# Bringing the stations of a pair closer together in an edge-attention kernel, and moving a one-hot from ScalarE to VectorE

## The chip, the cores and the metric

The kernel runs on one core of a Trainium2 chip. The metric is the device time of one execution in microseconds (us); lower is better. A core has five engines with instruction queues of their own: PE (TensorE, matmuls), DVE (VectorE), ACT (ScalarE), POOL (GpSimd) and SP (SyncE, which here only issues transfers). Each works through its queue in order; they meet by semaphores.

## The reference, cut to what matters

One graph-attention layer on 50000 nodes of 96 features (`D`), with 25000 edges sorted by `dst`; 8 heads of 12.

```python
h = jnp.maximum(_layernorm(x, axis=-1), 0.0)
Q_h = (h @ Wq + bq); K_h = (h @ Wk + bk); V_h = (h @ Wv + bv)   # each as (N, 8, 12)
E = (edge_attr @ We + be)
score = K_h[src] * Q_h[dst] / sqrt(12) * E
score = exp(clip(score.sum(-1, keepdims=True), -5.0, 5.0))
wV = segment_sum(V_h[src] * score, dst, N)
Z = segment_sum(score, dst, N)
out = x + wV / (Z + 1e-06)
```

## The kernel before

The edges are cut into 196 tiles of 128. A **pair** is one tile from the first half of the list and one from the second; there are 98 pairs (`PR`). For each pair POOL gathers the 128 source rows and the 128 destination rows of `x` for both tiles by four indirect transfers (L308), into a ring of 14 slots. Layer norm, projections, scores and messages are then made for the gathered rows alone. Since edges are sorted by destination, the sums of a tile go to a window of 384 consecutive nodes (`W`, three blocks of 128): a one-hot of 128 x 384 (edge against node of the window) is multiplied with the messages in `sums` (PE), and a `carry` matmul adds what the tile before left open. Then the window is divided by `Z`, added to the rows of `x` (`xw`, fetched by SP five pairs ahead) and stored by SP.

A pair passes stations, and each engine works at several pairs in one step `i` of a loop, in an order written out by hand. On VectorE one step is the function `work(i)`. In it, for pair `i`: `times_q` (L541), `times_e` (L546), `head_sums` (L551), `clips` (L558), the first one-hot `hot` and `carry` (`onehots`, L570 and L571); for pair `i-1`: `messages` (L562); for pair `i-2`: `z_inverse` (L579), `means` (L583), `finish` (L590); for pair `i+5`: `moments`, four `bn_stats` (L494). The rest of the norm is done once for two pairs, on tiles of 8 columns: `halves` and `spreads` (five small operations, L502 to L511), then, after ScalarE has made `rst0` by Ln and Exp (L318, L321), `newton0`, `newton1`, `newton2` and `shifts` (L517 to L535), spread among the other operations.

ScalarE makes in a step: `z_up` (L368), `turn` (the transposed rows out of PSUM, L339), the second one-hot `hot1` by two activations on 384 columns (`onehots1`, L358 and L362), `queries` (L345), `scores` (L350), `relu` (four, L330) and for two pairs at once `spread`. PE makes `transposes(i+2)`, `project(i+1)`, `sums(i-1)`. The last pair's `sums` takes six one-hots `hotf` (L574), made one per step in steps 1 to 6, in 36 instructions (L424).

`sums` has one accumulator `acc`. Pair j's `sums` waits for its messages, its one-hots and for `finish(j-1)` (semaphore `rows_ok`), and `z_inverse(j)` waits, through `z_up(j)`, for `sums(j)`.

Of the kernel before, what the change touches and what calls it, by code (L numbers as in the profile page):

```python
# [5 lines left out]
def gnn_edge_attention(nc, x, src, dst, edge_attr, wq, bq, wk, bk, we, be, wv, bv, out):  # L6
# [12 lines left out]
    P = 128  # L19
# [26 lines left out]
    with ctx:  # L46
# [28 lines left out]

        stats = sb("stats", [P, 2, 8, 6])
        msum = sb("msum", [P, 2, 8])
        mdif = sb("mdif", [P, 2, 8])
        mdif2 = sb("mdif2", [P, 2, 8])
        m2 = sb("m2", [P, 2, 8])  # L80
        dvar = sb("dvar", [P, 2, 8])
        lnv = sb("lnv", [P, 2, 8])
        rst0 = sb("rst0", [P, 2, 8])
        nwt = sb("nwt", [P, 2, 2, 8])
        rstd = sb("rstd", [P, 2, 8])
        nmr = sb("nmr", [P, 2, 8])
# [8 lines left out]
        hot = sb("hot", [P, 2, W])  # L95
        hot1 = sb("hot1", [P, 3, W])
        gap1 = sb("gap1", [P, 2, W])
        ndrel = sb("ndrel", [P, TILES])
# [51 lines left out]
        mdif_ok = sem("mdif_ok")  # L150
        m2_ok = sem("m2_ok")
# [19 lines left out]
        drel_ok = sem("drel_ok")  # L171
        gap1_ok = sem("gap1_ok")
        onehot1_ok = sem("onehot1_ok")
# [26 lines left out]

        def group(stage, j):

            if 0 <= j < PR and j % 2 == 0:
                stage(j // 2)
# [8 lines left out]
        def _(sp):  # L213
# [52 lines left out]
            for j in range(PR):  # L266
                at(fetch, j + AHEAD)
                if j % EL == EL - 4 and (j + 11) // EL < LAPS:
                    edges((j + 11) // EL)
                store(j, 0)  # L270
                store(j, 1)
# [42 lines left out]
        def _(act):  # L314
            def spread(g):
                b = g % 2
                act.wait_ge(stat_ok, g + 1)
                nc.scalar.activation(lnv[:, b, :], dvar[:, b, :], ACT.Ln, bias=eps[:, :],  # L318
                                     scale=1.0 / D).then_inc(ln_ok, 1)
                act.wait_ge(ln_ok, g + 1)  # L320
                nc.scalar.activation(rst0[:, b, :], lnv[:, b, :], ACT.Exp, scale=-0.5).then_inc(rst0_ok, 1)  # L321

            def relu(j, half):
                b = j // 2 % 2
                if half == 0:
                    act.wait_ge(norm_ok, j // 2 + 1)
                    need(act, turned, j - 1)
                for k in range(2):
                    n = 4 * (j % 2) + 2 * half + k
                    last = nc.scalar.activation(hb[:, j % 2, 2 * half + k, :], (xs, xd)[half][:, j % RING, k, :],  # L330
                                                ACT.Relu, bias=nmr[:, b, n:n + 1], scale=rstd[:, b, n:n + 1])
                if half == 1:
                    last.then_inc(h_ok, 1)
# [18 lines left out]
            def onehots1(j):  # L352

                if j == 0:
                    act.wait_ge(drel_ok, 1)
                if j == PR - 1:
                    return
                nc.scalar.activation(gap1[:, j % 2, :], woff[:, :], ACT.Abs,  # L358
                                     bias=ndrel[:, 2 * j + 1:2 * j + 2]).then_inc(gap1_ok, 1)
                act.wait_ge(gap1_ok, j + 1)  # L360
                need(act, acc_ok, j - 2)
                nc.scalar.activation(hot1[:, j % 3, :], gap1[:, j % 2, :], ACT.Relu, bias=1.0,  # L362
                                     scale=-1.0).then_inc(onehot1_ok, 1)

# [11 lines left out]
            for i in range(-4, PR + 2):  # L376
                at(z_up, i - 2)
                at(turn, i + 2)
                at(onehots1, i + 1)
                at(queries, i + 1)  # L380
                at(scores, i)
                at(lambda j: relu(j, 0), i + 3)
                at(lambda j: relu(j, 1), i + 3)
                group(spread, i + 4)

        @block.tensor
        def _(pe):
# [22 lines left out]
            def sums(j):  # L410
                b = j % 2
                pe.wait_ge(msg_ok, j + 1)
                if j < PR - 1:
                    pe.wait_ge(onehot_ok, j + 1)
                    pe.wait_ge(onehot1_ok, j + 1)
                else:
                    pe.wait_ge(last_ok, 1)
                need(pe, rows_ok, j)
                for k in range(2):
                    for s in range(S):  # L420
                        to = acc[:, S * k + s, :]
                        if j == PR - 1:
                            for n, t in enumerate(LAST[k]):
                                last = nc.tensor.matmul(to, hotf[:, 3 * k + n, s * P:(s + 1) * P], msgs[:, t, :],  # L424
                                                        start=n == 0, stop=n == 2)
                            continue
                        goes_on = s == 0 and j > 0
                        which = hot[:, b, :] if k == 0 else hot1[:, j % 3, :]
                        last = nc.tensor.matmul(to, which[:, s * P:(s + 1) * P], msgs[:, 2 * j + k, :],  # L429
                                                start=True, stop=not goes_on)  # L430
# [18 lines left out]
            for i in range(-2, PR + 1):  # L449
                at(transposes, i + 2)  # L450
                at(project, i + 1)
                at(sums, i - 1)
# [20 lines left out]
        def _(dve):  # L473
# [14 lines left out]
            def moments(j, half):  # L488
                b = j // 2 % 2
# [3 lines left out]
                for k in range(2):  # L493
                    last = V.bn_stats(stats[:, b, 4 * (j % 2) + 2 * half + k, :], part[:, j % RING, k, :])  # L494
# [3 lines left out]
            def halves(g):  # L498

                b = g % 2  # L500
                dve.wait_ge(stat_s, 2 * g + 2)
                V.tensor_tensor(mdif[:, b, :], stats[:, b, :, 1], stats[:, b, :, 4], ALU.subtract).then_inc(mdif_ok, 1)  # L502
                V.tensor_tensor(msum[:, b, :], stats[:, b, :, 1], stats[:, b, :, 4], ALU.add)
                V.tensor_tensor(m2[:, b, :], stats[:, b, :, 2], stats[:, b, :, 5], ALU.add)
                dve.wait_ge(mdif_ok, g + 1)
                V.tensor_tensor(mdif2[:, b, :], mdif[:, b, :], mdif[:, b, :], ALU.mult).then_inc(m2_ok, 1)

            def spreads(g):
                b = g % 2
                dve.wait_ge(m2_ok, g + 1)  # L510
                V.scalar_tensor_tensor(dvar[:, b, :], mdif2[:, b, :], 0.25 * D, m2[:, b, :],  # L511
                                       ALU.mult, ALU.add).then_inc(stat_ok, 1)

            def newton0(g):
                b = g % 2
                dve.wait_ge(rst0_ok, g + 1)
                V.scalar_tensor_tensor(nwt[:, b, 0, :], dvar[:, b, :], D * EPS, rst0[:, b, :],  # L517
                                       ALU.add, ALU.mult).then_inc(nw0, 1)

            def newton1(g):  # L520
                b = g % 2
                dve.wait_ge(nw0, g + 1)
                V.scalar_tensor_tensor(nwt[:, b, 1, :], nwt[:, b, 0, :], -0.5 / D, rst0[:, b, :],
                                       ALU.mult, ALU.mult).then_inc(nw1, 1)

            def newton2(g):
                b = g % 2
                dve.wait_ge(nw1, g + 1)
# [3 lines left out]
            def shifts(g):  # L532
                b = g % 2
                dve.wait_ge(rstd_ok, g + 1)
                V.scalar_tensor_tensor(nmr[:, b, :], msum[:, b, :], -0.5, rstd[:, b, :],  # L535
# [29 lines left out]
            def onehots(j):  # L565
                b = j % 2
                if j == PR - 1:
                    return
                need(dve, acc_ok, j - 1)
                V.tensor_scalar(hot[:, b, :], woff[:, :], drel[:, 2 * j:2 * j + 1], None, ALU.is_equal)  # L570
                V.tensor_copy(carry[:, b, :, 0], tail[:, 2 * j:2 * j + 2]).then_inc(onehot_ok, 1)  # L571
# [20 lines left out]
            def work(i):  # L592
                at(times_q, i)
                at(messages, i - 1)
                group(newton0, i + 3)
                at(z_inverse, i - 2)
                at(times_e, i)
                at(means, i - 2)
                group(newton1, i + 3)
                at(finish, i - 2)  # L600
                at(head_sums, i)
                group(newton2, i + 3)
                at(clips, i)
# [52 lines left out]
            V.tensor_tensor(ndrel[:, :], base[:, :], dcol[:, :], ALU.subtract).then_inc(drel_ok, 1)  # L656
# [23 lines left out]
            for i in range(-5, 0):  # L680
                work(i)
                if i == -5:
                    dve.wait_ge(viol_sum, 1)
                    V.tensor_copy(bad[:, :], ps[:, 7, 0:1]).then_inc(prep, 1)
            for i in range(PR + 2):
# [60 lines left out]
```

## Time and profile before

| | |
|---|---|
| time, median of 3 runs | 540.98 us (538.93 to 541.73) |
| the profiled execution: its time | 542.78 us |
| its span, first to last instruction | 541.0 us |
| busy: PE, DVE, ACT, POOL | 456.2, 462.2, 398.4, 374.7 us |
| mean granted TensorE clock | 0.973 of full |

The busy shares are means over the whole span. DVE and PE are busy for more than 8 tenths of it, POOL for 7 tenths, at an even rate until it stops with the last gather; time in which POOL prepares its next instruction isn't counted as busy. Matmul and other durations overlap: an instruction on DVE can start before the one ahead of it has ended, so a sum of durations is not a time.

### The profile page before, as it was taken

What the parts mean: (1) busy time and instruction counts of PE and PEld (TensorE: products, weight loads), DVE (VectorE), ACT (ScalarE), POOL (GpSimd) and SP (SyncE); (2) the same over time, 40 slices, a digit from 0 to 9 for tenths busy, and PEclk for the clock granted to TensorE, in tenths of its full rate; (3) what the DMA queues carried; (4) which work ended last, traced back from release to release, by engine and by line L of the source; (5) the groups of instructions that cost most, each with busy time, mean ns of one, the idle gap of its engine ahead of it and who ended that gap; (6) DMA issues with size and microseconds to landing.
All of it is one profiled execution on the core that took longest, in us unless ns stands there. A gap on an engine that the chain in (4) does not pass through costs nothing.

```text
span 541.0 us, 12786 instructions
## 1 busy us (share of the span) xinstructions
PE 456.2 (84%) x3356; PEld 421.5 (78%) x3356; DVE 462.2 (85%) x1869; ACT 398.4 (74%) x1077; POOL 374.7 (69%) x403
## 2 busy tenths in 40 slices
PE   1279998988989988989989798999898898999954
PEld 0269888888878877878888698888887887888854
DVE  6556999999988988988999779999998997999761
ACT  0367888887877887877888768888888886888710
POOL 6777777777777777777777777777777777775000
PEclk9999999999999999999999979999999998999986
DMA  4733765758557576675575745756757566665311
GB/s 103 185 77 84 217 165 162 221 156 208 170 151 213 159 188 166 171 198 155 168 213 161 208 126 165 214 169 165 211 162 211 152 166 179 170 164 155 107 56 33
DMA packets 96586, 87.90 MB, mean 162 GB/s; under 512 B 39676, under 2 KB 90242, under 8 KB 96514
## 3 DMA queue, kind: packets, MB, share of 16 engines
q1 hardware_dynamic: 83106, 67.78, 43.2%
q0 software_dynamic: 12544, 19.29, 15.5%
q8 instruction: 28, 0.46, 0.4%
q14 instruction: 44, 0.36, 0.2%
q10 hardware_dynamic: 864, 0.00, 0.1%
HBM read 58.12 MB, written 28.90 MB: 161 GB/s over the span
## 4 chain that ended last, share of the span: by engine, by line
POOL 44%; issue 17%; DVE 17%; PE 12%; ACT 6%; DMA 3%; SPq 1%; POOLq 0%; ACTq 0%
POOL xs L308 22%; POOL xd L308 22%; PE ps L429 4%; DVE ps L583 3%; DVE xw L590 3%; ACT hb L330 3%; PE ps L406 3%; DMA xd<-in_x_dram,idx 2%; PE ps L397 2%; DVE zinv L579 2%; DVE stats L494 2%; PE ps L424 1%; PE ps L432 1%; DVE ssum L551 1%; DVE hot L570 1%
## 5 line engine op out<-in xcount | busy, mean ns | idle before, releaser
L308 POOL DMA_INDIRECT xd<-in_x_dram,idx x196 | 187.1, 955 | 59.7 <-issue 59.7
L308 POOL DMA_INDIRECT xs<-in_x_dram,idx x196 | 185.8, 948 | 60.6 <-issue 57.0
L429 PE MATMUL ps<-msgs,hot 128*128 128x104 f32 x1164 | 187.4, 285 | 33.7 <-DVE xw L590 28.8
L429 PEld LDWEIGHTS ps<-msgs,hot 128*128 128x128 f32 x1164 | 157.8, 197 | 46.4 <-issue 46.4
L406 PE MATMUL ps<-w_all,tT 97*128 97x96 f32 (+1 forms) x1176 | 173.4, 299 | 9.9 <-DVE msgs L562 9.7
L406 PEld LDWEIGHTS ps<-w_all,tT 97*128 97x128 f32 x1176 | 165.5, 197 | 14.3 <-issue 12.4
L339 ACT ACTIVATE tT<-ps 96x768 f32<-96x768 f32 x98 | 78.9, 805 | 47.4 <-PE ps L397 46.5
L397 PE MATMUL ps<-ident,hb 128*96 128x128 f32 x392 | 76.8, 292 | 16.7 <-ACT hb L330 11.2
L330 ACT ACTIVATE hb<-xs,nmr,rstd 128x96 f32<-128x96 f32 x196 | 79.5, 453 | 0.8 <-DVE nmr L535 0.8
L330 ACT ACTIVATE hb<-xd,nmr,rstd 128x96 f32<-128x96 f32 x196 | 79.5, 453 | 0.0
L590 DVE TENSOR_TENSOR xw<-ps,xw 128x576 f32<-128x576 f32 x98 | 74.2, 758 | 1.8
L432 PE MATMUL ps<-msgs,carry 128*128 128x104 f32 x384 | 75.8, 280 | 0.0
L583 DVE TENSOR_TENSOR ps<-ps,zinv 128x576 f32<-128x576 f32 x98 | 73.8, 753 | 0.1
L579 DVE RECIPROCAL zinv<-zeps 128x48 f32<-128x48 f32 x98 | 44.3, 452 | 31.0 <-ACT zeps L368 30.1
L397 PEld LDWEIGHTS ps<-ident,hb 128*96 128x96 f32 x392 | 42.2, 131 | 33.1 <-ACT hb L330 27.9
L432 PEld LDWEIGHTS ps<-msgs,carry 128*128 128x128 f32 x384 | 59.6, 196 | 0.0
L494 DVE BATCH_NORM_STATS2 stats<-xs 128x6 f32<-128x96 f32 x196 | 40.5, 249 | 22.0 <-DMA xd<-in_x_dram,idx 21.6
L358 ACT ACTIVATE gap<-woff,ndrel 128x384 f32<-128x384 f32 x97 | 58.5, 603 | 0.0
L397 PE MATMUL ps<-ident,ea 128*96 128x128 f32 x196 | 55.1, 281 | 0.0
L362 ACT ACTIVATE hot<-gap 128x384 f32<-128x384 f32 x97 | 50.7, 523 | 3.1
L570 DVE TENSOR_SCALAR hot<-woff,drel 128x384 f32<-128x384 f32 x97 | 42.3, 436 | 0.0
L494 DVE BATCH_NORM_STATS2 stats<-xd 128x6 f32<-128x96 f32 x196 | 39.4, 243 | 0.0
(89 smaller groups left out, 399.0 us busy)
## 6 DMA issues: line engine op xcount, KB each, us to landing
xw<-in_x_dram SPq DMA_DIRECT2D x196, 144.0 KB
out_dram<-xw SPq DMA_DIRECT2D x196, 144.0 KB
ea<-in_edge_attr_dram SPq DMA_DIRECT2D x27, 336.0 KB
xs<-in_x_dram,idx POOLq DMA_INDIRECT x196
xd<-in_x_dram,idx POOLq DMA_INDIRECT x196
ea<-in_edge_attr_dram SPq DMA_DIRECT2D x1, 288.0 KB
erow<-in_src_dram SPq DMA_DIRECT2D x1, 49.0 KB
erow<-in_dst_dram SPq DMA_DIRECT2D x1, 49.0 KB
```

The costliest lines, as they stand in the source:

```text
L308: nc.gpsimd.indirect_dma_start(into[:, j % RING, k, :], None, x[:, :], bass.IndirectOffsetOnAxis(ap=which, axis=0),).then_inc(gathered[j % ...
L330: last = nc.scalar.activation(hb[:, j % 2, 2 * half + k, :], (xs, xd)[half][:, j % RING, k, :], ACT.Relu, bias=nmr[:, b, n:n + 1], scale=r ...
L339: nc.scalar.activation(tT[0:D, b, :, :], ps[0:D, 0:2, 0:3 * P], ACT.Copy).then_inc(t_ok, 1)
L358: nc.scalar.activation(gap1[:, j % 2, :], woff[:, :], ACT.Abs, bias=ndrel[:, 2 * j + 1:2 * j + 2]).then_inc(gap1_ok, 1)
L397: last = nc.tensor.transpose(ps[0:D, k, part * P:(part + 1) * P], what, ident[:, :])
L406: last = nc.tensor.matmul(ps[:, 2 + 2 * b + k, lo:hi], tT[:, b, k, part * P:(part + 1) * P], w_all[:, lo:hi], start=True, stop=True)
L429: last = nc.tensor.matmul(to, which[:, s * P:(s + 1) * P], msgs[:, 2 * j + k, :], start=True, stop=not goes_on)
L432: last = nc.tensor.matmul(to, carry[:, b, k, :], msgs[:, 2 * j - 2 + k, :], start=False, stop=True)
L494: last = V.bn_stats(stats[:, b, 4 * (j % 2) + 2 * half + k, :], part[:, j % RING, k, :])
L579: V.reciprocal(zinv[:, :, :], zeps[:, :, :]).then_inc(zinv_ok, 1)
L583: V.tensor_tensor(by_head(acc[:, :, 0:D]), by_head(acc[:, :, 0:D]), wide(zinv[:, :, :]), ALU.mult).then_inc(mean_ok, 1)
L590: V.tensor_tensor(slot, acc[:, :, 0:D], slot, ALU.add).then_inc(rows_ok, 1)
```

## The change

The stations are put closer together. VectorE's step now holds, for pair `i`, everything from `times_q` to `messages`; `z_inverse`, `means` and `finish` for pair `i-1`; `moments` for pair `i+3`. PE's step is `project(i+1)`, `transposes(i+2)`, `sums(i)`. The norm is done for every pair by itself, on 4 columns: four `bn_aggr` give mean and variance, in place of the five small operations for two pairs, and the four Newton operations follow in the same step. Both one-hots are made by VectorE (one operation each), and ScalarE's two activations for the second one are gone, with the tile `ndrel`. The copy into `carry` has a semaphore of its own.

```diff
@@ scalar @@
-            for i in range(-4, PR + 2):
-                at(z_up, i - 2)
-                at(turn, i + 2)
-                at(onehots1, i + 1)
+            for i in range(-3, PR + 1):
+                at(z_up, i - 1)
+                at(lambda j: relu(j, 0), i + 2)
+                at(lambda j: relu(j, 1), i + 2)
                 at(queries, i + 1)
                 at(scores, i)
-                at(lambda j: relu(j, 0), i + 3)
-                at(lambda j: relu(j, 1), i + 3)
-                group(spread, i + 4)
+                at(turn, i + 2)
+                at(spread, i + 3)
@@ tensor @@
-            for i in range(-2, PR + 1):
+            for i in range(-2, PR):
+                at(project, i + 1)
                 at(transposes, i + 2)
-                at(project, i + 1)
-                at(sums, i - 1)
+                at(sums, i)
@@ vector @@
+            def spreads(j):
+                b = j % 2
+                dve.wait_ge(stat_s, j + 1)
+                for k in range(4):
+                    last = V.bn_aggr(mv[:, b, k, :], stats[:, b, k, :])
+                last.then_inc(stat_ok, 1)
+
-            def onehots(j):
+            def onehots(j, k):
                 b = j % 2
                 if j == PR - 1:
                     return
+                V.tensor_scalar(hot[:, b, k, :], woff[:, :], drel[:, 2 * j + k:2 * j + k + 1], None,
+                                ALU.is_equal).then_inc(onehot_ok, 1)
+
+            def carries(j):
                 need(dve, acc_ok, j - 1)
-                V.tensor_scalar(hot[:, b, :], woff[:, :], drel[:, 2 * j:2 * j + 1], None, ALU.is_equal)
-                V.tensor_copy(carry[:, b, :, 0], tail[:, 2 * j:2 * j + 2]).then_inc(onehot_ok, 1)
+                V.tensor_copy(carry[:, j % 2, :, 0], tail[:, 2 * j:2 * j + 2]).then_inc(carry_ok, 1)
@@ work(i) @@
                 at(times_q, i)
-                at(messages, i - 1)
-                group(newton0, i + 3)
-                at(z_inverse, i - 2)
+                at(carries, i + 1)
                 at(times_e, i)
-                at(means, i - 2)
-                group(newton1, i + 3)
-                at(finish, i - 2)
+                at(z_inverse, i - 1)
                 at(head_sums, i)
-                group(newton2, i + 3)
+                at(means, i - 1)
                 at(clips, i)
-                group(shifts, i + 3)
-                at(onehots, i)
-                at(lambda j: moments(j, 0), i + 5)
-                at(lambda j: moments(j, 1), i + 5)
-                group(halves, i + 4)
-                group(spreads, i + 4)
+                at(finish, i - 1)
+                at(messages, i)
+                at(lambda j: moments(j, 0), i + 3)
+                at(lambda j: moments(j, 1), i + 3)
+                at(spreads, i + 3)
+                at(lambda j: onehots(j, 0), i + 1)
+                at(newton0, i + 3)
+                at(lambda j: onehots(j, 1), i + 1)
+                for stage in (newton1, newton2, shifts):
+                    at(stage, i + 3)
```

## Rows read from the trace of the kernel before

**Rows 1.** The page, busy us (share of the span) and instructions of each engine.
```profile
PE 456.2 (84%) x3356; PEld 421.5 (78%) x3356; DVE 462.2 (85%) x1869; ACT 398.4 (74%) x1077; POOL 374.7 (69%) x403
```

**Rows 2.** Waits: engine, line, waited for: us in total, times, longest us.
```profile
POOL xd L308 <- issue: 59.7, 196, 0.3
...
DVE zinv L579 <- ACT zeps L368: 30.1, 38, 7.7
...
DVE stats L494 <- DMA xd<-in_x_dram,idx: 21.6, 18, 5.0
```

**Rows 3.** Chain of work that ended last, 494 to 541 us: start us, us, what.
```profile
494.90 3.52 DMA xd<-in_x_dram,idx
498.44 0.75 DVE stats L494 x4
...
526.16 7.24 PE ps L424 x36
...
534.96 0.76 DVE xw L590
```

**Rows 4.** Timeline of DVE, one step: start us, us, engine, line, operation, tiles.
```profile
254.57 0.34 DVE L541 TENSOR_TENSOR kq<-ps,qs 128x192 f32<-128x192 f32 x1
254.83 0.34 DVE L562 TENSOR_TENSOR msgs<-ps,msgs 128x192 f32<-128x192 f32 x1
...
255.28 0.45 DVE L579 RECIPROCAL zinv<-zeps 128x48 f32<-128x48 f32 x1
...
255.65 0.30 DVE L546 TENSOR_TENSOR kqe<-ps,kq 128x192 f32<-128x192 f32 x1
...
255.86 0.75 DVE L583 TENSOR_TENSOR ps<-ps,zinv 128x576 f32<-128x576 f32 x1
...
256.64 0.76 DVE L590 TENSOR_TENSOR xw<-ps,xw 128x576 f32<-128x576 f32 x1
...
257.32 0.34 DVE L551 TENSOR_REDUCE ssum<-kqe 128x16 f32<-128x192 f32 x1
...
257.70 0.18 DVE L558 TENSOR_SCALAR clip<-ssum 128x16 f32<-128x16 f32 x1
...
257.78 0.43 DVE L570 TENSOR_SCALAR hot<-woff,drel 128x384 f32<-128x384 f32 x1
...
258.13 0.16 DVE L571 COPY carry<-tail 128x2 f32<-128x2 f32 x1
258.20 0.40 DVE L494 BATCH_NORM_STATS2 stats<-xs 128x6 f32<-128x96 f32 x2
...
258.95 0.17 DVE L502 TENSOR_TENSOR mdif<-stats 128x8 f32<-128x8 f32 x1
...
259.46 0.17 DVE L511 SCALAR_TENSOR_TENSOR dvar<-mdif,m 128x8 f32<-128x8 f32 x1
...
259.54 0.35 DVE L541 TENSOR_TENSOR kq<-ps,qs 128x192 f32<-128x192 f32 x1
```

**Rows 5.** The same timeline: the way of a norm from DVE over ACT back.
```profile
259.66 0.30 ACT L318 ACTIVATE lnv<-dvar,eps 128x8 f32<-128x8 f32 x1
...
260.24 0.17 DVE L517 SCALAR_TENSOR_TENSOR nwt<-dvar,rst 128x8 f32<-128x8 f32 x1
```

**Rows 6.** The same timeline: the first and the last matmuls of one `sums`, and a `relu`.
```profile
257.55 0.44 PE L429 MATMUL ps<-msgs,hot 128*128 128x104 f32 x2
...
258.03 0.82 ACT L330 ACTIVATE hb<-xs,nmr,rstd 128x96 f32<-128x96 f32 x2
...
258.94 0.61 PE L429 MATMUL ps<-msgs,hot 128*128 128x104 f32 x4
```

**Rows 7.** Timeline of DVE at the start: `times_q` of pair 0.
```profile
30.85 0.34 DVE L541 TENSOR_TENSOR kq<-ps,qs 128x192 f32<-128x192 f32 x1
```

**Rows 8.** Stretches: us, busy us of PE, PEld, DVE, ACT, POOL, PEclk, DMA share, GB/s.
```profile
304.00:310.60 6.60, 4.53 (x36) 3.97 (x34) 4.16 (x18) 3.90 (x11) 4.78 (x6) 1.00 0.94 257
310.60:317.40 6.80, 6.51 (x29) 6.54 (x30) 4.51 (x19) 3.87 (x11) 5.27 (x6) 0.50 0.48 126
```

More of the change, by code:

```diff
@@ L73, in gnn_edge_attention @@
         xw = sb("xw", [P, XW, 2, S * D])
[L76 to L86, printed above, removed]
+        stats = sb("stats", [P, 2, 4, 6])
+        mv = sb("mv", [P, 2, 4, 2])
+        lnv = sb("lnv", [P, 2, 4])
+        rst0 = sb("rst0", [P, 2, 4])
+        nwt = sb("nwt", [P, 2, 2, 4])
+        rstd = sb("rstd", [P, 2, 4])
+        nmr = sb("nmr", [P, 2, 4])
         hb = sb("hb", [P, 2, 4, D])
@@ L94, in gnn_edge_attention @@
         msgs = sb("msgs", [P, TILES, C])
[L95 to L98, printed above, removed]
+        hot = sb("hot", [P, 2, 2, W])
         carry = sb("carry", [P, 2, 2, P])
@@ L149, in gnn_edge_attention @@
         stat_s = sem("stat_s")
-        mdif_ok = sem("mdif_ok")
-        m2_ok = sem("m2_ok")
         stat_ok = sem("stat_ok")
@@ L170, in gnn_edge_attention @@
         onehot_ok = sem("onehot_ok")
-        drel_ok = sem("drel_ok")
-        gap1_ok = sem("gap1_ok")
-        onehot1_ok = sem("onehot1_ok")
+        carry_ok = sem("carry_ok")
         last_ok = sem("last_ok")
@@ L199, in at @@
                 stage(j)
-        def group(stage, j):
-            if 0 <= j < PR and j % 2 == 0:
-                stage(j // 2)
         def window(a, start):
@@ L267, in _ @@
                 at(fetch, j + AHEAD)
-                if j % EL == EL - 4 and (j + 11) // EL < LAPS:
-                    edges((j + 11) // EL)
+                if j % EL == EL - 3 and (j + 10) // EL < LAPS:
+                    edges((j + 10) // EL)
                 store(j, 0)
@@ L314, in _, with spread @@
         def _(act):
[L315 to L320, printed above, removed]
+            def spread(j):
+                b = j % 2
+                act.wait_ge(stat_ok, j + 1)
+                nc.scalar.activation(lnv[:, b, :], mv[:, b, :, 1], ACT.Ln, bias=eps[:, :]).then_inc(ln_ok, 1)
+                act.wait_ge(ln_ok, j + 1)
                 nc.scalar.activation(rst0[:, b, :], lnv[:, b, :], ACT.Exp, scale=-0.5).then_inc(rst0_ok, 1)
             def relu(j, half):
-                b = j // 2 % 2
+                b = j % 2
                 if half == 0:
-                    act.wait_ge(norm_ok, j // 2 + 1)
+                    act.wait_ge(norm_ok, j + 1)
                     need(act, turned, j - 1)
                 for k in range(2):
-                    n = 4 * (j % 2) + 2 * half + k
-                    last = nc.scalar.activation(hb[:, j % 2, 2 * half + k, :], (xs, xd)[half][:, j % RING, k, :],
-                                                ACT.Relu, bias=nmr[:, b, n:n + 1], scale=rstd[:, b, n:n + 1])
+                    last = nc.scalar.activation(hb[:, b, 2 * half + k, :], (xs, xd)[half][:, j % RING, k, :], ACT.Relu,
+                                                bias=nmr[:, b, 2 * half + k:2 * half + k + 1],
+                                                scale=rstd[:, b, 2 * half + k:2 * half + k + 1])
                 if half == 1:
@@ L350, in scores @@
                 nc.scalar.activation(msgs[:, 2 * j:2 * j + 2, D:C], clip[:, j % 2, :, :], ACT.Exp).then_inc(exp_ok, 1)
[L352 to L363, printed above, removed]
             def z_up(j):
@@ L413, in sums @@
                 if j < PR - 1:
-                    pe.wait_ge(onehot_ok, j + 1)
-                    pe.wait_ge(onehot1_ok, j + 1)
+                    pe.wait_ge(onehot_ok, 2 * j + 2)
+                    pe.wait_ge(carry_ok, j + 1)
                 else:
@@ L427, in sums @@
                         goes_on = s == 0 and j > 0
-                        which = hot[:, b, :] if k == 0 else hot1[:, j % 3, :]
-                        last = nc.tensor.matmul(to, which[:, s * P:(s + 1) * P], msgs[:, 2 * j + k, :],
+                        last = nc.tensor.matmul(to, hot[:, b, k, s * P:(s + 1) * P], msgs[:, 2 * j + k, :],
                                                 start=True, stop=not goes_on)
@@ L488, in moments @@
             def moments(j, half):
-                b = j // 2 % 2
+                b = j % 2
                 if half == 0:
@@ L492, in moments @@
                 part = (xs, xd)[half]
-                for k in range(2):
-                    last = V.bn_stats(stats[:, b, 4 * (j % 2) + 2 * half + k, :], part[:, j % RING, k, :])
+                V.bn_stats(stats[:, b, 2 * half, :], part[:, j % RING, 0, :])
+                last = V.bn_stats(stats[:, b, 2 * half + 1, :], part[:, j % RING, 1, :])
                 if half == 1:
                     last.then_inc(stat_s, 1)
[L498 to L517, printed above, removed]
+            def spreads(j):
+                b = j % 2
+                dve.wait_ge(stat_s, j + 1)
+                for k in range(4):
+                    last = V.bn_aggr(mv[:, b, k, :], stats[:, b, k, :])
+                last.then_inc(stat_ok, 1)
@@ L518, in newton0, with newton1 @@
+            def newton0(j):
+                b = j % 2
+                dve.wait_ge(rst0_ok, j + 1)
+                V.scalar_tensor_tensor(nwt[:, b, 0, :], mv[:, b, :, 1], eps[:, :], rst0[:, b, :],
                                        ALU.add, ALU.mult).then_inc(nw0, 1)
[L520 to L523, printed above, removed]
+            def newton1(j):
+                b = j % 2
+                dve.wait_ge(nw0, j + 1)
+                V.scalar_tensor_tensor(nwt[:, b, 1, :], nwt[:, b, 0, :], -0.5, rst0[:, b, :],
@@ L524, in newton1, with newton2, shifts @@
                                        ALU.mult, ALU.mult).then_inc(nw1, 1)
-            def newton2(g):
-                b = g % 2
-                dve.wait_ge(nw1, g + 1)
+            def newton2(j):
+                b = j % 2
+                dve.wait_ge(nw1, j + 1)
                 V.scalar_tensor_tensor(rstd[:, b, :], nwt[:, b, 1, :], 1.5, rst0[:, b, :],
                                        ALU.add, ALU.mult).then_inc(rstd_ok, 1)
[L532 to L535, printed above, removed]
+            def shifts(j):
+                b = j % 2
+                dve.wait_ge(rstd_ok, j + 1)
+                V.scalar_tensor_tensor(nmr[:, b, :], mv[:, b, :, 0], -1.0, rstd[:, b, :],
@@ L655, in _ @@
             V.tensor_tensor(drel[:, :], dcol[:, :], base[:, :], ALU.subtract)
-            V.tensor_tensor(ndrel[:, :], base[:, :], dcol[:, :], ALU.subtract).then_inc(drel_ok, 1)
             V.tensor_tensor(tail[:, 2:TILES], dcol[:, 0:TILES - 2], first[:, 2:TILES], ALU.is_equal)
@@ L678, in _ @@
             V.tensor_reduce(vsum[:, :], vio[:, :, :].rearrange("p a t -> p (a t)"), AX, ALU.max).then_inc(viol_in, 1)
-            for i in range(-5, 0):
+            for i in range(-3, 0):
                 work(i)
-                if i == -5:
+                if i == -3:
                     dve.wait_ge(viol_sum, 1)
                     V.tensor_copy(bad[:, :], ps[:, 7, 0:1]).then_inc(prep, 1)
-            for i in range(PR + 2):
+            for i in range(PR + 1):
                 work(i)
```

## The prediction

> **What bounds the kernel now.** I read the page first: DVE and PE are busy for 85% and 84% of the span, POOL for 69% [rows 1]. By shares one would look at DVE, but shares don't tell who waits for whom. So next the waits. POOL has 0.30 us of "issue" ahead of each gather into `xd` (59.7 us, 196 times [rows 2]), and I take the other half to be alike. A gather thus takes its busy 0.95 us (374.7 us over some 392 of them [rows 1]) and 0.30, together 1.25 us, and the four of a pair 5.0 us. 98 pairs at 5.0 us are 490 us, and the last gather starts at 494.90 [rows 3], so POOL paces itself from the first to the last and stands for nobody. DVE waits for gathers 18 times, 21.6 us in all [rows 2]: the compute side is at times ahead of POOL. At the end it isn't behind either: the last transfer lands at 498.42 and the last pair's `moments` start at 498.44 [rows 3]. So the kernel is POOL's 495 us, and a drain of 42.6 us from 498.4 to 541.0, through which the last pair passes seven more steps.
>
> What the compute side could do at best is close to that. In the timeline of one DVE step [rows 4] `times_q` starts at 254.57 and again at 259.54, 4.97 us later, with `z_inverse` held up by `sums` and `z_up` (38 such waits, 30.1 us [rows 2]). The margin between DVE's step and POOL's 5.0 us is what this change spends.
>
> **How DVE's rows add up.** In [rows 4] two rules can be read. An operation that needs nothing of the one ahead starts 0.08 us before that one ends: `messages` at 254.83 behind a `times_q` of 0.34 from 254.57; `head_sums` at 257.32 behind a `finish` that ends at 257.40. An operation that needs the result ahead of it starts 0.04 us after its end: `finish` at 256.64 behind `means` (ends 256.61), `clips` at 257.70 behind `head_sums` (ends 257.66). The step of the new order can be laid out with these two gaps and the durations of the rows.
>
> At one place the Trainium skill says otherwise: by "VectorE: DVE Perf Modes", section "The DRAIN you can't avoid", the next operation doesn't start until the pipe is empty. By that a new step would be the sum of full durations, some 6.8 us; the rows above show starts 0.08 us ahead of the end, and the sum goes by them.
>
> **The new step, laid out from 0.** `times_q` 0 (0.35). `carries` 0.27, hidden: `times_e` needs `times_q` and starts at 0.39 anyhow. `z_inverse` 0.61 (0.45). `head_sums` 0.98 (0.34). `means` 1.24 (0.75). `clips` 1.91. `finish` must wait for `means`: 2.03 (0.76). `messages` 2.71 (0.35). `moments` 2.98. `spreads` needs all four `bn_stats`: 3.74, as `mdif` before starts at 258.95, 0.75 us behind 258.20 [rows 4].
>
> Four `bn_aggr`: the trace doesn't show one. It reads 6 and writes 2 elements a partition. The nearest row is `dvar`, 8 elements: 0.17 us, the next start 0.08 later [rows 4]; the dearest near one is a `bn_stats` on 96 columns, two of which take 0.40 us (0.24 each and 0.16 apart, by the overlap of 0.08). Below stands zero. I take 0.085 apart and 0.17 long, since size sets it nearer to `dvar`; 0.16 apart and 0.25 long is the upper end. So `spreads` takes 3.74 to 4.08, its last ends at 4.17 (upper end: 4.38 and 4.47).
>
> First one-hot: 4.08, 0.35 to the next start (257.78 to 258.13 [rows 4], of which I take 0.33, as its mean duration is a little under that row's). DVE is free at 4.41. Now `newton0` needs `rst0`. In [rows 5] `dvar` ends at 259.63, Ln starts 259.66, and `newton0` at 260.24: 0.61 us from the end of the statistic to `newton0`, with ACT idle. So `newton0` can start at 4.17 + 0.61 = 4.78: DVE stands for 0.37 us in each step. Before, `newton0` stood a whole block of other work behind `spreads`; now only one one-hot is between them. Behind it on DVE are the second one-hot, the rest of the norm and the next pair's `times_q`, so this wait is on the path. Second one-hot 4.87, `newton1` 5.20, `newton2` 5.40 and `shifts` 5.60 (0.165 + 0.04 each), next `times_q` 5.68. **Period 5.67 us.** Against before, by pair: the second one-hot +0.33, four `bn_aggr` for half of five small operations about nothing, the Newton chain once per pair and closely spaced (three dependent gaps) +0.4, the `rst0` wait +0.37, less the waits for `z_inverse`.
>
> **Is anyone else later?** PE has 456.2 us in 98 pairs, 4.66 us [rows 1]; it isn't. The accumulator loop: `messages` ends at 3.06, `sums` starts 0.15 us behind its releaser (`finish` ends at 257.40 [rows 4], `sums` starts at 257.55) and takes 2.0 us (to 259.55 [rows 6]), so ends at 5.2, before the next step's `carries` (5.67 + 0.27) needs it. The loop itself is 0.15 + 2.0, `z_up` 0.25 (what 533.40 to 535.72 [rows 3] leaves besides `z_inverse`, `means`, `finish` and their gaps) and `z_inverse` to the end of `messages` 2.45: 4.9 us. At a period of 5.67 it has 0.8 us in hand, and the new semaphore of `carries` costs nothing; it would be the bound if DVE's own step fell under 4.9. ACT: `relu` of a pair is four at 0.36 apart (two end within 0.82 [rows 6]), from 0.12 to 1.65, then `queries`, then `scores` when `clips` ends at 2.08; the exponent is there by 2.35, ahead of `messages` at 2.71. ACT loses two activations; nobody here waits for it but at `rst0`, so I cost that at nothing. POOL asks for a slot 13 pairs behind `relu`, and its 5.0 us now run ahead and stop at the ring's end: 0.67 us a pair in hand. The fetches of SP hang on `finish`, five pairs ahead as before, and nothing in their order moves but `edges`, by one step.
>
> **The sum.** Start: `times_q(0)` is at 30.85 before [rows 7]; there is less ahead of it now (`newton` follows at once, `ndrel` is gone) but `newton0(2)` stands before it: 29 us. From there 95 steps with `moments`: 95 x 5.67 = 538.7. The six `hotf`, hidden in gather waits before, 6 x 0.33 = 2.0. That is step 95 at 569.7. Steps 95 and 96 have no norm; the accumulator loop sets 4.9 each: 579.5. `messages(97)` ends 3.06 later, PE starts 0.15 behind: 582.7. The last `sums` 7.24 and `z_up` to `finish` 2.3 (533.40 to 535.72 [rows 3]): 592.2. To the end of the span 5.3, as from 535.72 to 541.0: 597.5. The profiled execution lies 1.8 us above its span, and the median as much below that: **597.5 us, 10% slower.** The two steps fewer in the drain are in this sum; they are worth some 10 us if POOL bounds, and nothing where DVE does.
>
> **Rivals.**
> (a) The `rst0` wait is hidden, or dependent gaps are shorter: period 5.3, 29 + 503.5 + 2 + 27.8 = 562. For it: it is DVE's bare issue time. Against: the 0.61 us stand in the row. 0.12.
> (b) `bn_aggr` at its upper end: period 5.67 + 0.30 = 5.97, 626 us. Each 0.1 us is 9.5 us. 0.14.
> (c) The TensorE clock. It fell to half (310.6 to 317.4) after a stretch in which PE was busy 4.53 of 6.60 us [rows 8]; in the new step PE has some 1.0 us of gaps in 5.67. A fall costs a step up to 1 us; in every third step that is 32 us: 630. Against: that is 18% of the time against 31% in the stretch ahead of the fall. 0.07.
> (d) The other side: DVE keeps POOL's pace. Then the last `moments` is at 498.4 as before and the drain is four steps short of seven: rest of step 94 1.9, two at 4.9, then 3.2 + 7.24 + 2.3 + 5.3: 528 us. It decides if the period is under (541 - 597.5) / 95 below mine, at 5.08. That asks for `bn_aggr` at zero (0.34) and also most of the wait gone. 0.05.
> (e) The page's rule on the drain, as a mechanism of this kernel: a step of the full durations, 6.8 us or more, 705 us. The rows speak against it. 0.01.
> The forecast itself, periods of 5.45 to 5.85, 577 to 615: 0.61.
>
> **Numbers.** Likeliest 597.5. Range 566 to 628: the forecast, nearly all of (b), half of (c), and the upper part of (a). No change is what a measurement here tells to 0.5%, a period of 5.05 to 5.11; I give 0.02 to it, out of (a), 0.05 to faster, which is (d), and the rest to slower.
>
> **What the new profile would show.** `times_q` to `times_q` 5.67 us in the middle; DVE's waits led by `newton0` for `rst0`, some 95 times 0.37 = 35 us; no wait of `moments` for gathers but the first; POOL waiting for `hb` with waits over 0.3 us, or ending long before DVE; `bn_aggr` at 0.17 us; DVE busy about 500 us. I am wrong if `moments` still waits for DMA late in the run, if `z_inverse` or `carries` waits for `sums` in most steps (then PE's side is slower than laid out), or if the clock is often at half.

## The result, and the profile after

The changed kernel takes 595.78 us (median of 4 runs, 594.96 to 596.92) against 541.36 us before (4 runs): a ratio of 1.1014, interval 1.0973 to 1.1056. The forecast was 597.5.

The page of the changed kernel, busy us by engine. DVE is up from 462.2 to 528.0 us [rows 1], ACT down from 398.4 to 342.2; PE and POOL do the same work in a longer span.

```profile
PE 451.4 (76%) x3356; PEld 410.2 (69%) x3356; DVE 528.0 (89%) x2309; ACT 342.2 (58%) x981; POOL 374.5 (63%) x403
```

Its waits (engine, line, waited for: us in total, times, longest us). Against [rows 2], DVE's wait of `moments` for gathers is gone altogether, POOL is as before, and the first of DVE's waits is now `newton0` (L475) for `rst0`, once in nearly every step.

```profile
POOL xd L291 <- issue: 59.7, 196, 0.3
...
DVE nwt L475 <- ACT rst L303: 35.5, 97, 3.5
...
DVE zinv L540 <- ACT zeps L337: 6.3, 2, 4.6
...
DVE msgs L520 <- ACT msgs L332: 2.7, 3, 1.1
...
DVE carry L532 <- PE ps L396: 1.7, 3, 1.2
```

One step of its DVE (timeline: start us, us, engine, line, operation), to be held against [rows 4]. `times_q` (L499) comes again after 5.63 us, from 254.32 to 259.95, instead of 4.97. The only hole is the 0.30 us ahead of `newton0` at 259.01. Four `bn_aggr` (L469) fill 0.38 us, 0.157 each by their mean, so their starts lie about 0.075 apart. From there to the end of the step one sees the closely spaced chain: `newton1` 259.48, `newton2` 259.67, `shifts` 259.87, each starting when the one ahead has ended. From 85 us to step 95 every step takes 5.63 or 5.64 us; the nine ahead of that take 5.6 to 7.3.

```profile
254.32 0.35 DVE L499 TENSOR_TENSOR kq<-ps,qs 128x192 f32<-128x192 f32 x1
254.58 0.16 DVE L532 COPY carry<-tail 128x2 f32<-128x2 f32 x1
254.70 0.36 DVE L504 TENSOR_TENSOR kqe<-ps,kq 128x192 f32<-128x192 f32 x1
254.98 0.44 DVE L540 RECIPROCAL zinv<-zeps 128x48 f32<-128x48 f32 x1
255.34 0.29 DVE L509 TENSOR_REDUCE ssum<-kqe 128x16 f32<-128x192 f32 x1
255.55 0.75 DVE L544 TENSOR_TENSOR ps<-ps,zinv 128x576 f32<-128x576 f32 x1
256.21 0.40 DVE L516 TENSOR_SCALAR clip<-ssum 128x16 f32<-128x16 f32 x1
256.33 0.76 DVE L551 TENSOR_TENSOR xw<-ps,xw 128x576 f32<-128x576 f32 x1
257.01 0.34 DVE L520 TENSOR_TENSOR msgs<-ps,msgs 128x192 f32<-128x192 f32 x1
257.27 0.25 DVE L460 BATCH_NORM_STATS2 stats<-xs 128x6 f32<-128x96 f32 x1
...
258.03 0.38 DVE L469 BATCH_NORM_AGGREGATE mv<-stats 128x2 f32<-128x6 f32 x4
258.33 0.39 DVE L527 TENSOR_SCALAR hot<-woff,drel 128x384 f32<-128x384 f32 x1
259.01 0.22 DVE L475 SCALAR_TENSOR_TENSOR nwt<-mv,eps,rst 128x4 f32<-128x4 f32 x1 [0.30 <-ACT rst L303]
259.15 0.41 DVE L527 TENSOR_SCALAR hot<-woff,drel 128x384 f32<-128x384 f32 x1
259.48 0.15 DVE L481 SCALAR_TENSOR_TENSOR nwt<-nwt,rst 128x4 f32<-128x4 f32 x1
259.67 0.16 DVE L487 SCALAR_TENSOR_TENSOR rstd<-nwt,rst 128x4 f32<-128x4 f32 x1
259.87 0.16 DVE L493 SCALAR_TENSOR_TENSOR nmr<-mv,rstd 128x4 f32<-128x4 f32 x1
259.95 0.35 DVE L499 TENSOR_TENSOR kq<-ps,qs 128x192 f32<-128x192 f32 x1
```

The start and the end, from DVE's timeline and, for the end, the chain that ended last (start us, us, what). Step 0 begins at 29.51, step 95 at 569.78; the last `sums` takes 4.28 us, where it took 7.24 before [rows 3].

```profile
29.51 0.35 DVE L499 TENSOR_TENSOR kq<-ps,qs 128x192 f32<-128x192 f32 x1
...
569.78 0.35 DVE L499 TENSOR_TENSOR kq<-ps,qs 128x192 f32<-128x192 f32 x1
```

```profile
582.15 0.28 DVE msgs L520
582.43 0.04 issue
582.47 4.28 PE ps L392 x36
586.77 0.22 ACT zeps L337
...
588.31 0.76 DVE xw L551
```

POOL's gathers: durations in ns (min/median/max), first and last start in us. The last starts at 496.6, against 494.9 before, and `moments` for it is made in step 94, some 70 us later. POOL was ahead by the ring's slots and hardly felt it.

```profile
L291 POOL DMA_INDIRECT xd<-in_x_dram,idx x196: 940/944/1798, 5.2 to 496.6; - x196
```

### The profile page after: what moved, and what is told of

Read it like the earlier page. It is cut to its first block, busy times and chain, and to the rows that moved or that the text cites. A ratio compares the mean times of both kernels' runs of the same rounds, so it can differ in the third digit from the quotient of the medians.

```text
span 593.9 us, 13036 instructions
## 1 busy us (share of the span) xinstructions
PE 451.4 (76%) x3356; PEld 410.2 (69%) x3356; DVE 528.0 (89%) x2309; ACT 342.2 (58%) x981; POOL 374.5 (63%) x403
## 4 chain that ended last, share of the span: by engine, by line
DVE 72%; issue 11%; ACT 9%; PE 7%; SPq 1%; DMA 0%; ACTq 0%
DVE xw L551 10%; DVE mv L469 6%; DVE zinv L540 6%; DVE hot L527 5%; DVE stats L461 5%; DVE stats L460 5%; DVE kqe L504 5%; ACT lnv L301 5%; DVE msgs L520 4%; DVE kq L499 4%; DVE clip L516 4%; DVE nwt L475 3%; DVE ssum L509 3%; ACT rst L303 3%; DVE rstd L487 3%
## 5 line engine op out<-in xcount | busy, mean ns | idle before, releaser
L311 ACT ACTIVATE hb<-xs,nmr,rstd 128x96 f32<-128x96 f32 x196 | 80.7, 458 | 37.3 <-DVE nmr L493 35.4
L527 DVE TENSOR_SCALAR hot<-woff,drel 128x384 f32<-128x384 f32 x194 | 78.3, 404 | 0.0
L301 ACT ACTIVATE lnv<-mv,eps 128x4 f32<-128x4 f32 x98 | 29.1, 297 | 78.7 <-DVE mv L469 78.7
L337 ACT ACTIVATE zeps<-ps 128x48 f32<-128x48 f32 x98 | 20.7, 211 | 61.5 <-PE ps L396 54.9
L475 DVE SCALAR_TENSOR_TENSOR nwt<-mv,eps,rst 128x4 f32<-128x4 f32 x98 | 21.9, 223 | 35.7 <-ACT rst L303 35.5
L469 DVE BATCH_NORM_AGGREGATE mv<-stats 128x2 f32<-128x6 f32 x392 | 37.2, 157 | 3.3
```

Of the source, the lines that this page charges most:

```text
L311: last = nc.scalar.activation(hb[:, b, 2 * half + k, :], (xs, xd)[half][:, j % RING, k, :], ACT.Relu, bias=nmr[:, b, 2 * half + k:2 * half ...
L469: last = V.bn_aggr(mv[:, b, k, :], stats[:, b, k, :])
L527: V.tensor_scalar(hot[:, b, k, :], woff[:, :], drel[:, 2 * j + k:2 * j + k + 1], None, ALU.is_equal).then_inc(onehot_ok, 1)
```

## The experiments

The theory: before, POOL's gathers set 5.0 us a pair; now DVE's own step does, with 5.63, of which 0.3 is a wait for ScalarE. Rivals to it: the gathers or transfers still count; the loop over `sums` is the bound; each operation on DVE costs its issue time wherever it stands. Each run has its own runs of the kernel before on the same chip; medians of these were 541.7 to 542.8.

**Who is the bound: three gathers in place of four.** The same edit in both kernels:

```diff
                     for side, into in ((0, xs), (1, xd)):
+                        if j >= RING and k == 1 and side == 1:
+                            continue
```

> The kernel before, but from pair 14 on the fourth gather of each pair is left out (the destination rows of the second tile stay those of an earlier pair, so the output differs). POOL then needs 3.75 us a pair. If POOL's pace bounds the kernel before, the time falls until the compute side's own pace shows, 4.8 us a pair by the trace: 84 pairs by 0.2 us, less what is waited now, so about 525 to 532 us. If the compute side bounds it, the time stays at 541.

> The changed kernel, but from pair 14 on the fourth gather of each pair is left out (the output differs). If DVE's own step bounds the changed kernel, nothing moves: 595.8 us within 2. If the gathers or what they take from the other transfers still cost something, it falls by more than 5.

Before falls to 522.68 us, ratio 0.9646 (0.9602 to 0.9691). After stays: 595.65 us against 595.78. The output of both is wrong by what the gather leaves out, so only their times say something. Each chip's own runs of before give e2 a ratio of 1.0978 (1.0936 to 1.102) where the changed kernel has 1.1014, which can't be told apart. So POOL bounds the kernel before and not the changed one. In the kernel before without the fourth gather, POOL itself begins to wait for free slots; in its waits stands

```profile
POOL xs L310 <- ACT hb L332: 49.9, 41, 1.6
```

where before its gathers waited for next to nothing but their own issue [rows 2]: the compute side has become the slower. It is 20 us faster than its own runs of before, more than the 9 to 16 expected. In its middle two steps take 9.54 us (`times_q` starts at 356.29 and at 365.83), so the compute side's own pace is 4.77 us, and the one of before 5.0.

**The wait for `rst0`, and the one-hot.** First the order alone, then the second one-hot back on ScalarE (with the two activations of the kernel before, between `scores` and `turn`):

```diff
-                at(newton0, i + 3)
                 at(lambda j: onehots(j, 1), i + 1)
+                at(newton0, i + 3)
```

> The changed kernel with newton0 put behind the second one-hot instead of in front of it. By the theory that each step pays the wait for rst0 on DVE: the wait of 0.30 us goes, but the second one-hot no longer covers the 0.26 us between newton0 and newton1 (it covered 0.17 of them), so a step is 5.42 instead of 5.63: 0.21 x 95 = 20 us, 576 us. If the wait is idle time that something else (sums, ScalarE) would fill anyhow, it stays at 596.

```diff
@@ vector @@
-                at(lambda j: onehots(j, 1), i + 1)
@@ scalar @@
+                at(onehots1, i + 1)
                 at(turn, i + 2)
```

> The changed kernel with the second one-hot made by ScalarE again, by the two activations of the kernel before, between scores and turn. DVE loses 0.33 us of issue, but behind newton0 the dependent newton1 must now wait 0.26 us: 5.42 a step, 576 us, like e3. If ScalarE's 1.1 us more a pair come in the way of turn or of spread, less is won: 580 to 596. If every operation of DVE is worth its full 0.33 us, 565.

e3 takes 579.04 us (1.0683, 1.0635 to 1.0732), e4 577.64 us (1.0642, 1.0597 to 1.0687). Both are some 17 to 18 us below the changed kernel, near the 576 expected, and they agree with each other although one removes a wait of 0.3 us a step and the other an operation of 0.33. In e3's waits `newton0` waits three times, all ahead of 30 us, and its DVE runs without a hole from 32 us to the drain, a step in its middle taking 5.42 to 5.54 us:

```profile
DVE nwt L475 <- ACT rst L303: 7.0, 3, 3.5
```

This is how it looks in e4's DVE timeline: with the one-hot gone the hole ahead of `newton0` remains, and what the one-hot hid behind `newton0` comes out (255.49 to 255.75).

```profile
254.76 0.39 DVE L546 TENSOR_SCALAR hot<-woff,drel 128x384 f32<-128x384 f32 x1
255.49 0.22 DVE L494 SCALAR_TENSOR_TENSOR nwt<-mv,eps,rst 128x4 f32<-128x4 f32 x1 [0.34 <-ACT rst L308]
255.75 0.16 DVE L500 SCALAR_TENSOR_TENSOR nwt<-nwt,rst 128x4 f32<-128x4 f32 x1
```

The second one-hot is therefore worth 18 us where it stands, not 32, with ScalarE's two activations in its place. The rival "issue time anywhere" (565) is out.

**The one-hot alone, in the kernel before.**

```diff
                 V.tensor_scalar(hot[:, b, :], woff[:, :], drel[:, 2 * j:2 * j + 1], None, ALU.is_equal)
+                V.tensor_scalar(hot1[:, b, :], woff[:, :], drel[:, 2 * j + 1:2 * j + 2], None, ALU.is_equal)
@@ scalar @@
-                at(onehots1, i + 1)
```

> The kernel before with this part of the change alone: the second one-hot made by VectorE, beside the first. If each operation on DVE is worth its issue time wherever it stands, 97 x 0.33 = 32 us: 574. By the theory that it is the path that counts: there it stands in a stretch in which DVE later waits for z_inverse (0.3 to 0.7 us in every second step) and the gathers leave another 0.2 us a pair, so most is hidden: 541 to 548 us.

543.75 us, ratio 1.0022 (0.999 to 1.0054): no difference. The waits of DVE shrank to make room; against [rows 2] `z_inverse` waits 14.2 us instead of 30.1, and `moments` 9.3 instead of 21.6, 28 us less in all, for 97 operations of 0.33. Two things limit what this says. The edit also takes the two activations off ScalarE, and only the sum of both is measured. And two steps take 10.04 us there (`times_q` starts at 246.36 and at 256.40), 5.02 each: the one-hot uses up the margin between 4.77 (e1) and POOL's 5.0, it isn't free for DVE.

```profile
DVE zinv L578 <- ACT zeps L368: 14.2, 7, 7.8
DVE stats L492 <- DMA xd<-in_x_dram,idx: 9.3, 5, 4.3
```

**The price of `bn_aggr`.** Four more, ahead of the four that count:

```diff
+                for k in range(4):
+                    V.bn_aggr(spare[:, b, k, :], stats[:, b, k, :])
                 for k in range(4):
                     last = V.bn_aggr(mv[:, b, k, :], stats[:, b, k, :])
```

> The changed kernel with four more bn_aggr per pair, into a tile that nobody reads, ahead of the four that count. If one costs the 0.075 us that lie between their starts, each step is 0.30 us longer: 595.8 + 28 = 624. If DVE had slack in a step, less; if a bn_aggr blocked DVE for its whole 0.157 us, 655.

635.88 us (1.1745, 1.1693 to 1.1797), 40 us more than the changed kernel where 28 were expected. In DVE's timeline a step at full clock takes 5.90 us, from 247.89 to 253.79, which is 0.27 more for four. But the mean granted clock is 0.931 against 0.983: at half clock for (1 - 0.931) x 2 x 631 = 87 us instead of 20. One such stretch, in PE's and DVE's timelines: `sums` slows from 256.88 on, `carries` waits for it, and the step from 259.73 takes 7.58 us.

```profile
255.49 0.43 PE L366 MATMUL ps<-ident,hb 128*96 128x128 f32 x2 [0.94 <-ACT hb L312]
...
256.88 0.76 PE L397 MATMUL ps<-msgs,hot 128*128 128x104 f32 x2 [0.52 <-DVE msgs L523]
```

```profile
247.89 0.35 DVE L502 TENSOR_TENSOR kq<-ps,qs 128x192 f32<-128x192 f32 x1
...
253.79 0.35 DVE L502 TENSOR_TENSOR kq<-ps,qs 128x192 f32<-128x192 f32 x1
...
259.73 0.35 DVE L502 TENSOR_TENSOR kq<-ps,qs 128x192 f32<-128x192 f32 x1
...
260.66 0.17 DVE L535 COPY carry<-tail 128x2 f32<-128x2 f32 x1 [0.58 <-PE ps L397]
```

The stretches of the same run (us; busy us of PE, PEld, DVE, ACT, POOL; PEclk; DMA share; GB/s): PE works without a gap at half clock.

```profile
257.00:260.70 3.70, 3.70 (x17) 3.70 (x18) 2.72 (x19) 0.74 (x4) 2.79 (x4) 0.50 0.61 175
```

So four `bn_aggr` more cost 0.27 us in line, 0.07 each, some 26 us in 95 steps, and the other 14 us go with the clock; that they come from the clock alone I infer from these waits and did not isolate.

**The norm one step further away.** `moments` and `spreads` for pair i+4, the Newton operations for i+3 among the operations of the next step, ScalarE's order fitted to it, and PE's `transposes(i+2)` ahead of `project(i+1)` again. e8 also has e4's edit, with the first activation ahead of `turn` and the second behind it:

```diff
                 at(times_q, i)
+                at(newton0, i + 3)
                 at(carries, i + 1)
                 at(times_e, i)
+                at(newton1, i + 3)
                 at(z_inverse, i - 1)
+                at(newton2, i + 3)
                 at(head_sums, i)
+                at(shifts, i + 3)
...
-                at(lambda j: moments(j, 0), i + 3)
+                at(lambda j: moments(j, 0), i + 4)
...
@@ scalar, its order after z_up @@
+                at(turn, i + 2)
                 at(scores, i)
+                at(lambda j: relu(j, 0), i + 3)
+                at(queries, i + 1)
+                at(lambda j: relu(j, 1), i + 3)
+                at(spread, i + 4)
```

> The changed kernel with its norm one step further from its use: moments and bn_aggr for pair i+4, Ln and Exp behind them, and the Newton operations for pair i+3 spread among the next step's operations; ScalarE's and PE's orders fitted to that, both one-hots still on DVE. By the theory (the 0.30 us wait and the closely spaced dependent operations are the cost, not the one-hot), a step is 5.03 us, as laid out with the same gaps; POOL needs 5.0. With two steps fewer in the drain: 536 to 540 us. If the count of DVE's operations is the cost, it stays near 5.6 us a step, 590.

> As e7, with the second one-hot on ScalarE, its two activations set apart in ScalarE's order. DVE's step is then 4.7 us, the loop over sums 4.9, POOL's gathers 5.0 bound: last gather as before, and a drain two steps shorter than before: 531 to 536 us.

e7 takes 542.70 us (1.0032, 0.9992 to 1.0071): with the same operations on DVE, both one-hots and all `bn_aggr` among them, nearly all of the 54 us lost are back. Its step is 5.08 us (`means` at 250.39 and at 255.47), a little over the 5.03 laid out, and the time is 3 us above the 536 to 540 expected.

```profile
250.39 0.76 DVE L544 TENSOR_TENSOR ps<-ps,zinv 128x576 f32<-128x576 f32 x1
...
255.47 0.76 DVE L544 TENSOR_TENSOR ps<-ps,zinv 128x576 f32<-128x576 f32 x1
```

e7 changes ScalarE's and PE's orders too. But in e3 DVE had no hole left to fill, so that a faster ScalarE or PE could have won nothing there; what e7 wins over e3, 36 us, must come from DVE's order.

e8, with one operation less on DVE, is no faster: 543.90 us. That expectation missed. Its DVE timeline shows why:

```profile
251.33 0.22 DVE L499 SCALAR_TENSOR_TENSOR nwt<-mv,eps,rst 128x4 f32<-128x4 f32 x1
251.79 0.17 DVE L556 COPY carry<-tail 128x2 f32<-128x2 f32 x1 [0.24 <-PE ps L420]
251.87 0.35 DVE L528 TENSOR_TENSOR kqe<-ps,kq 128x192 f32<-128x192 f32 x1
```

DVE stands at `carries` until `sums` is done, and makes `times_e`, which doesn't need `sums`, only then: it has moved into the loop `sums`, `z_inverse`, `means`, `finish`, `messages`, `sums`, of 5.12 us (`sums` starts at 249.72 and 254.84).

**Shortening that loop.** e12 moves `times_e` and one Newton operation ahead of the wait:

```diff
-                at(carries, i + 1)
                 at(times_e, i)
                 at(newton1, i + 3)
                 at(z_inverse, i - 1)
+                at(carries, i + 1)
```

e9 to e11 instead put all the work on the window of pair i-1 behind `messages(i)`. Against e7's and e8's order on DVE (e10 and e11 without the last line, the one-hot being on ScalarE):

```diff
-                at(carries, i + 1)
...
-                at(z_inverse, i - 1)
...
-                at(shifts, i + 3)
-                at(means, i - 1)
                 at(clips, i)
-                at(finish, i - 1)
-                at(messages, i)
                 at(lambda j: moments(j, 0), i + 4)
                 at(lambda j: moments(j, 1), i + 4)
+                at(shifts, i + 3)
                 at(spreads, i + 4)
+                at(messages, i)
+                at(z_inverse, i - 1)
                 at(lambda j: onehots(j, 0), i + 1)
+                at(means, i - 1)
+                at(carries, i + 1)
+                at(finish, i - 1)
                 at(lambda j: onehots(j, 1), i + 1)
```

PE's order there is `project(i+1)`, `transposes(i+2)`, `sums(i)` as in the changed kernel; ScalarE's is `scores(i)`, the first `relu` half of i+3, `z_up(i-1)`, and the rest behind it; in e9 the second `relu` half follows at once, in e10 it comes later. e11 changes ScalarE's order in e10 alone:

```diff
                 at(scores, i)
-                at(lambda j: relu(j, 0), i + 3)
+                at(lambda j: relu(j, 1), i + 2)
+                at(onehots1, i)
                 at(z_up, i - 1)
+                at(spread, i + 4)
                 at(gaps1, i + 1)
-                at(onehots1, i + 1)
-                at(spread, i + 4)
                 at(queries, i + 1)
-                at(lambda j: relu(j, 1), i + 3)
+                at(lambda j: relu(j, 0), i + 3)
                 at(turn, i + 2)
```

> As e7, but in DVE's step the work on the window of pair i-1 (z_inverse, means, finish) stands behind messages(i), with the first one-hot and the copy into carry in its gaps. The loop over sums is then sums 2.0 + z_up and z_inverse 0.8 + one-hot 0.3 + means 0.8 + finish 0.8 = 4.7 instead of 5.1, and DVE's own step 5.05. By the theory DVE bounds it: as e7, 537 to 542 us.

> As e9, with the second one-hot on ScalarE. DVE's step 4.7, the loop 4.7, ScalarE 4.65: by the theory POOL's 5.0 us a pair bound it again, the last gather starts at 495 and the drain is two steps shorter than before: 533 to 537 us. If e8's 5.1 us a step did not come from the loop over sums with carries and times_e in it, it stays at 542.

> As e10, with ScalarE's order changed alone: z_up no longer stands behind a relu that waits for the late shifts, which held it 0.55 us back in e10's loop over sums (5.11 us a step). The loop is then 4.6 us, DVE's own step 4.7, ScalarE's 4.65, and POOL's 5.0 bound: 532 to 537 us. If ScalarE with 4.65 us of work finds no room for it, it stays at 545 or above.

> As e8, with times_e and one Newton operation ahead of carries, and carries behind z_inverse: in e8 DVE stood 0.24 us at carries for sums and only then made times_e, so that both lay in the loop over sums (5.12 us a step). The loop is then 4.9, and POOL's 5.0 bound: last gather at 495 us, drain two steps shorter than before: 532 to 537 us. If the loop is longer for another reason, it stays at 542.

e9 missed by far, 579.40 us (1.0662, 1.0625 to 1.0699) where 537 to 542 were expected, and e10 missed too, 545.98 (1.0047, 1.0022 to 1.0073) against 533 to 537. In e9's ACT timeline `z_up` stands behind two `relu` that wait for `shifts`, now late in DVE's step; the last `sums` matmul is done at 253.71, and `z_up` starts at 254.62. DVE stands for it ahead of `z_inverse` in every step, in e10 as in e9 (98 waits, 45.0 and 45.5 us).

```profile
253.89 0.82 ACT L311 ACTIVATE hb<-xs,nmr,rstd 128x96 f32<-128x96 f32 x2 [0.49 <-DVE nmr L493]
...
254.62 0.19 ACT L337 ACTIVATE zeps<-ps 128x48 f32<-128x48 f32 x1
```

```profile
254.84 0.45 DVE L540 RECIPROCAL zinv<-zeps 128x48 f32<-128x48 f32 x1 [0.39 <-ACT zeps L337]
```

Here a wait stands again between two neighbours in DVE's queue: `z_inverse` needs `z_up`, this waits behind `relu`, and this for `shifts` of the same step. With it each operation on DVE counts in full: a step takes 5.48 us in e9 and 5.11 in e10, and the second one-hot, the main difference between them, is worth 33 us.

With ScalarE's order mended alone, e11 takes 535.01 us (0.9875, 0.9844 to 0.9907), and e12 533.78 us (0.9848, 0.9818 to 0.9878): both beat the kernel before, by less than 2% but clear of the noise. In e12 a step is 4.99 us (the third `bn_stats` starts at 249.99 and 254.98), its last gather starts at 493.4, and the chain of the last 44 us runs through `sums` and DVE, not through a gather:

```profile
509.22 0.47 PE ps L420 x2
...
514.04 0.59 PE ps L420 x2
...
520.34 5.91 PE ps L416 x36
```

That POOL would set e12's pace was thus only half right: the loop over `sums` and POOL are now equal within what the traces tell. What e12 gains over before is the drain, two steps shorter: its last pair's `moments` start at 499.3 us, against 498.4 before, and the span ends 34.6 us later, against 42.6. Of these 8 us 1.3 are the last `sums`, 5.91 instead of 7.24.

## Why the prediction was right

**What bounds before.** POOL's self-pacing gathers: confirmed by e1. The compute side's pace was read a little too slow, 4.8 us against 4.77 in e1's middle.

**DVE becomes the bound.** Confirmed by e2, and by the waits: no `moments` waits for a gather any more.

**The step.** Laid out as 5.67 us, measured 5.63. The 0.04 are what several small differences leave. `newton0` starts 4.69 us into the step (254.32 to 259.01), laid out at 4.78: 0.04 of that are the `bn_aggr`, taken at 0.085 apart and 0.075 measured, the rest small ones ahead of and behind them. But `newton0` is 0.22 us long, not 0.17, and gives 0.05 back. The gaps of 0.08 ahead of the end and 0.04 behind it held line by line, and the 0.61 us from the statistics to `newton0` is 0.60 (258.41 to 259.01). The wait was put at 0.37 us; the profile has 0.30 as idle, as the one-hot's end is counted to it. Its sum, 35.5 us, agrees with the 35 forecast by luck: 7.4 of it are three waits in the filling of the pipeline, up to 3.5 us long, and the steps' own make some 28. What I didn't say is that the wait and the second one-hot are not additive: e3 and e4 each give back 17 to 18 us, not 28 and 32, since the one-hot also covers the gap between `newton0` and `newton1`.

**The sum.** Step 0 at 29.51 (29 said), step 95 at 569.78 (569.7 said), `messages(97)` done at 582.43 (582.6 said). That this agrees so well is partly luck: 95 x 0.04 = 3.8 us less in the step are made up for by the slow steps at the start, with two stretches at half clock (45 to 52 and 69 to 79 us) and with 3.2 us of waits of `messages` and `carries`. Two rows of the stretches show the clock's part:

```profile
46.00:60.00 14.00, 12.87 (x83) 12.34 (x82) 12.58 (x54) 7.19 (x22) 10.87 (x11) 0.79 0.49 134
240.00:250.00 10.00, 8.00 (x62) 7.42 (x62) 9.20 (x45) 6.21 (x18) 7.56 (x9) 1.00 0.52 145
```

**The term that missed** is the last `sums`: 7.24 us carried over from before, 4.28 measured. Before, the granted clock from 526 to 533.5 us was 0.57 of full, 0.201 us for each of the 36 matmuls; here it was full, and each took 0.119. The idle time right ahead doesn't explain it: PE idled 2.5 us there before and 2.7 us here. Before, the clock had been at half since 522.1 us, four us ahead of these matmuls, behind idle times of 1.0 and 2.5 us; here idle times of 0.7, 0.5 and 1.3 us stood ahead of the 2.7, and it fell only when PE's work was over. Which of these differences decides it, no run here tells, so that this part of the sum can't be carried over from one kernel to another. With the 0.5 us less behind `finish` this makes the forecast of the span 597.5 instead of 593.9. The median was taken as equal to the span; it came out 1.9 us above it, so that the forecast of the time, off by 1.7 us, looks better than that of the span, off by 3.6.

**The rivals.** (a) and (b) are settled by the step itself. (c), the clock, was real but small here (0.983, above the 0.973 before); e6 shows that it is not far away: with 0.3 us more of gaps a step it cost about 14 us, by the inference above. (d) needs the norm further away or a shorter loop, as e11 and e12 show; by itself the change doesn't reach it. (e), the full durations, is contradicted by each overlap in the step above: `head_sums` starts at 255.34 while `z_inverse` runs to 255.42. The prediction took only half of the section of the Trainium skill that it names ("VectorE: DVE Perf Modes", section "The DRAIN you can't avoid"): the same paragraph says that a next operation that is not held starts earlier, and with that the trace agrees.

**The signs.** DVE was to be busy about 500 us; it is busy 528.0, so the forecast of that share was too low although the step was right. And one sign was loose: I offered that POOL might wait for `hb`. It waits 5.5 us in all; the ring of 14 slots just took up the lead of 0.63 us a pair, some eleven pairs by the end.

## What to carry to other kernels

Shortening the distance between stations saves at the drain once and pays in every step, if a result that another engine must make lies between two neighbours in one queue. Lay the step of each engine out with gaps from the rows (independent, dependent, round trip over another engine), and compare it with the pace of what bounds now: 0.63 us more in each of 95 steps make 60 us, and the shorter drain gave some 6 of them back. And before counting an operation's issue time as lost or won, look at what it covers: 97 one-hots cost nothing in one place (e5), 18 us in another (e4), and in a third all of their 32 us of issue time (e9 against e10).

## What was not expected of the hardware

The granted clock. In the changed kernel PE idles some 1.2 us of 5.63, mostly in two gaps, and the clock stays full through whole hundreds of us; with steps of 5.90 (e6), in which it idles 0.94 and 0.52 us, the clock falls again and again. And `bn_aggr` on 6 values a partition is 0.157 us long and 0.075 from start to start, a little under one operation on 8 columns (0.17 and 0.08 [rows 4]). A pair's four take 0.30 us, as much as a pair's half of the five that they replace (258.95 to 259.54 [rows 4]).
